# A graph kernel's message stage: the second linear map with the transposed edge features stationary and the weights moving

**Profile.** One profiled execution on the slowest core, in us unless ns is written; L12 is line 12 of the kernel. 1 busy time (PEld: TensorE's weight loads), 2 busy tenths in 40 slices (PEclk: granted clock), 3 DMA queues, 4 the chain that ended last, 5 costly groups with the idle time before them and its releaser, 6 DMA issues.

```text
span 6385.1 us, 227589 instructions
## 1 busy us (share of the span) xinstructions
PE 5967.2 (93%) x48182; PEld 4370.4 (68%) x48183; DVE 5501.1 (86%) x17614; ACT 3747.7 (59%) x12831; POOL 4714.7 (74%) x4057
## 2 busy tenths in 40 slices
PE   6899999999999988899999999999999999999976
PEld 5555555555555555567777777777777777777754
DVE  2899999999999989988888888888888888888878
ACT  2566666666666654456666666666666666666622
POOL 2777777777777755557777777777777777777778
PEclk8999999999999988899999999999999999999999
DMA  5889998888898864479999999999999999999998
GB/s 192 227 263 263 263 264 263 263 263 264 264 264 263 263 206 152 154 149 165 166 166 165 166 165 166 166 166 165 166 166 165 166 166 166 166 166 166 165 284 293
DMA packets 1269305, 1298.01 MB, mean 203 GB/s; under 512 B 220815, under 2 KB 1180560, under 8 KB 1269168
## 3 DMA queue, kind: packets, MB, share of 16 engines
q0 software_dynamic: 328176, 468.28, 46.5%
q1 hardware_dynamic: 941090, 829.29, 42.2%
HBM read 695.18 MB, written 601.74 MB: 203 GB/s over the span
## 4 chain that ended last, share of the span: by engine, by line
PE 54%; issue 3%; DVE 3%; POOL 2%; DMA 0%; ACT 0%; DVEq 0%; POOLq 0%; SPq 0%; ACTq 0%
PE PS L973 12%; PE PS L952 11%; PE PS L941 11%; PE PS L989 9%; PE PS L1003 6%; PE PS L1000 2%; PE PS L911 1%; POOL d_n L603 1%; DVE arena L1274 1%; PE PS L961 1%; DVE arena L1266 1%; POOL out L597 0%; DVE stat L1282 0%; PE PS L919 0%; PE PS L960 0%
## 5 line engine op out<-in xcount | busy, mean ns | idle before, releaser
L585 POOL DMA_INDIRECT part<-arena,c_idx x1664 | 2585.6, 1554 | 759.1 <-issue 708.2
L546 POOL DMA_INDIRECT big<-h_tab,big x1664 | 1632.0, 981 | 512.0 <-PE PS L864 244.6
L864 PE MATMUL PS<-big 128*128 128x260 f32 x3328 | 952.9, 409 | 162.5 <-DVE big L1171 156.9
L660 ACT ACTIVATE big<-PS,arena 128x128 f32<-128x128 f32 x1664 | 513.6, 359 | 667.0 <-PE PS L854 667.0
L1179 DVE TENSOR_TENSOR big<-big,PS 128x260 f32 x1664 | 699.8, 421 | 210.1 <-PE PS L864 152.8
L952 PE MATMUL PS<-arena 128*128 128x256 f32 x3328 | 869.2, 384 | 1.6 <-DVE arena L1340 1.3
L973 PE MATMUL PS<-arena,w2m 64*64 64x128 f32 (+2 forms) x13312 | 859.2, 316 | 0.0
L864 PEld LDWEIGHTS PS<-big 128*128 128x128 f32 x3328 | 563.8, 189 | 422.1 <-issue 227.0
L1316 DVE TENSOR_TENSOR arena<-PS,arena 128x384 f32<-128x384 f32 x832 | 463.7, 557 | 426.3 <-PE PS L989 413.7
L941 PE MATMUL PS<-ident,arena 128*128 128x128 f32 x4992 | 728.6, 282 | 1.2 <-DVE arena L1350 1.2
L730 ACT COPY arena<-PS 128x384 f32<-128x384 f32 x1664 | 722.0, 491 | 3.2 <-PE PS L941 3.2
(11 more groups left out here) (182 smaller groups left out, 11630.3 us busy)
## 6 DMA issues: line engine op xcount, KB each, us to landing
w_tab<-big SPq DMA_DIRECT2D x416, 520.0 KB
arena<-w_tab SPq DMA_DIRECT2D x1664, 130.0 KB
part<-arena SPq DMA_DIRECT2D x1664, 32.1 KB
ot_tab<-big SPq DMA_DIRECT2D x416, 128.0 KB
arena<-ot_tab SPq DMA_DIRECT2D x416, 128.0 KB
arena<-src_tab SPq DMA_DIRECT2D x416, 128.0 KB
arena<-part SPq DMA_DIRECT2D x392, 128.5 KB, 3.5
big<-h_tab,big POOLq DMA_INDIRECT x1664
```

Source lines behind the costliest of these rows:

```text
L546: pool.indirect_dma_start(hg[:, s, k, :], None, h_tab, bass.IndirectOffsetOnAxis(ap=sidx[:, s, k:k + 1], axis=0)).then_inc(s_hg[s], 16)
L585: pool.indirect_dma_start(part[q], bass.IndirectOffsetOnAxis(ap=c_idx[:, s, k:k + 1], axis=0), o_cmb[:, s, k, :], None, compute_op=ALU.add ...
L864: mm(PS[:, 2 + k % 2, 0:HW], oh[:, p, k, :], hg[:, p, k, :], start=True, stop=True).then_inc(s_agg, 1)
```

**Starting point.**

- Time, median of 3 runs: 6377.99 us (6374.91 to 6380.39)
- Span of the profiled execution: 6385.1 us
- TensorE products, busy: 5967.2 us, 93%
- TensorE weight loads, busy: 4370.4 us, 68%
- VectorE, busy: 5501.1 us, 86%
- ScalarE, busy: 3747.7 us, 59%
- GpSimd, busy: 4714.7 us, 74%
- Chain that ended last: TensorE 54%, issue 3%, VectorE 3%, GpSimd 2%

**Task.**

```python
w = h @ fc_w3 * (1.0 / np.sqrt(64.0))
wA, wB, wC, wD = jnp.split(w, 4, axis=1)
es = ys[dst]
ev = yv[dst]
m0a = wA * es * sh0
m0b = wD * jnp.einsum('eud,ed->eu', ev, sh1) * INV_SQRT3
m1a = wB[:, :, None] * es[:, :, None] * sh1[:, None, :]
m1b = wC[:, :, None] * ev * sh0[:, :, None]
mid_s = jnp.concatenate([m0a, m0b], axis=1)
mid_v = jnp.concatenate([m1a, m1b], axis=1)
ns = jax.ops.segment_sum(mid_s, src, num_segments=N)
nv = jax.ops.segment_sum(mid_v, src, num_segments=N)
...
os_ = ns @ w2_s * inv2 + sc_s
ov = jnp.einsum('nud,uv->nvd', nv, w2_v) * inv2 + sc_v
```

**Modification.** The second map now takes each transposed block of `midT` as stationary operand and moves the weights: one product of 64 columns for the scalar part and two of 128 columns for the vector parts, for each window. Its result comes out with edges on the partitions. `oT_sb`, ScalarE's copy into it and the five transposes back go away. The weights lie in `w2m` as five blocks of 64 columns, padded with zeros. The map stands at the end of TensorE's step and works on the windows of the step's own transposes, one step earlier than before; `o_sb` has two buffers; the PSUM banks are dealt out anew; ScalarE's small copies change places and VectorE's two operations on `o_v` act one step earlier.

```diff
--- before.py
+++ after.py
@@ -138,7 +138,7 @@
         rank = rank_i[:, :].bitcast(F32)
         rank_b = sb("rank_b", [P, 1], BF16)
         rank_top = sb("rank_top", [P, 1])
-        w2m = sb("w2m", [P, 3, MUL])
+        w2m = sb("w2m", [P, 5 * MUL])
         gfull = sb("gfull", [P, D])
         srcF = sb("srcF", [P, T])
         valid = sb("valid", [P, T], BF16)
@@ -258,8 +258,7 @@
         c_ot = cut(2 * GROUP * P // 2).bitcast(BF16).rearrange("p (s k e) -> p s k e", s=2, k=GROUP)
         mid = cut(2 * PAIR * 6 * MUL).rearrange("p (s k c u) -> p s k c u", s=2, k=PAIR, c=6)
         midT = cut(PAIR * 3 * P).rearrange("p (k c e) -> p k c e", k=PAIR, c=3)
-        oT_sb = cut(5 * P).rearrange("p (j e) -> p j e", j=5)
-        o_sb = cut(PAIR * D).rearrange("p (k d) -> p k d", k=PAIR)
+        o_sb = cut(2 * PAIR * D).rearrange("p (s k d) -> p s k d", s=2, k=PAIR)
         same = cut(TURN * PAIR * P).rearrange("p (s k e) -> p s k e", s=TURN, k=PAIR)
         o_cmb = cut(TURN * PAIR * OR).rearrange("p (s k d) -> p s k d", s=TURN, k=PAIR)
         evs = cut(PAIR * 3 * MUL).rearrange("p (k d u) -> p k d u", k=PAIR, d=3)
@@ -269,12 +268,11 @@
         c_d = sb("c_d", [P, TURN, PAIR])
         c_idx = sb("c_idx", [P, TURN, PAIR], I32)
         c_sh = sb("c_sh", [P, TURN, PAIR, 3])
-        Y_BANK, T_BANK, O_BANK, OT_BANK, SUM_BANK = (0, 1), (2, 3), 4, (5, 6), 7
-        oT = PS[:, 5:7, :].rearrange("p b n -> p (b n)")[:, P:6 * P].rearrange("p (j e) -> p j e", j=5)
-        OT_S, OT_A, OT_D = 0, 1, (3, 2, 4)
-        o_s = PS[:, T_BANK[1], 3 * P:4 * P]
-        o_v = PS[:, O_BANK, :].rearrange("p (j k u) -> p k j u", j=4, k=PAIR)
-        counts = PS[:, OT_BANK[1], 2 * P:2 * P + PAIR * 2].rearrange("p (k c) -> p k c", k=PAIR)
+        Y_BANK, T_BANK, V_BANK, SUM_BANK, S_BANK, COUNT_BANK = (0, 1), (2, 3), 4, 5, 6, 7
+        o_s = PS[:, S_BANK, 0:PAIR * MUL].rearrange("p (k u) -> p k u", k=PAIR)
+        o_v = PS[:, V_BANK, :].rearrange("p (k j u) -> p k j u", k=PAIR, j=4)
+        summed = PS[:, SUM_BANK, :].rearrange("p (k d) -> p k d", k=PAIR)
+        counts = PS[:, COUNT_BANK, 0:PAIR * 2].rearrange("p (k c) -> p k c", k=PAIR)
         c_num = sb("c_num", [P, TURN, PAIR, 2])
 
 
@@ -303,8 +301,8 @@
          s_bout, s_br, s_bmid, s_blo) = sems(
             "b", "rden t sum skip v m e elu s mv rstd x1 xp xT y out r mid lo")
         s_bin, s_bst = sems("b_in", slots), sems("b_st", slots)
-        (s_cy, s_csh, s_csame, s_cix, s_cpr, s_cmid, s_ccnt, s_cnum, s_cmt, s_cmT, s_coT, s_coTsb, s_co, s_cos, s_cov, s_cturn, s_csum, s_ccmb) = sems(
-            "c", "y sh same ix pr mid cnt num mt mT oT oTsb o os ov turn sum cmb")
+        (s_cy, s_csh, s_csame, s_cix, s_cpr, s_cmid, s_ccnt, s_cnum, s_cmt, s_cmT, s_co, s_cos, s_cov, s_cturn, s_csum, s_ccmb) = sems(
+            "c", "y sh same ix pr mid cnt num mt mT o os ov turn sum cmb")
         s_cw, s_add = sems("c_w", slots), sems("c_add", slots)
         s_cin, s_cpa = sems("c_in", "0 1"), sems("c_pa", "0 1")
         (s_dsum, s_ddeg, s_ddn, s_do, s_dsq, s_dms, s_drs, s_dn, s_dz, s_dmv, s_drstd, s_dout) = sems(
@@ -318,7 +316,7 @@
         HUGE, RANGE = 1e30, 60.0
         IN_RANGE = "both rows are clamped to their range where they are built"
         N_W_ATT = 2 + 2 * H
-        N_W = 2 + 8 + 3 + 2 * 6 + 4
+        N_W = 2 + 8 + 5 + 2 * 6 + 4
         NCH = NB // CHUNK
         xv = xT.rearrange("(k p) n -> p k n", p=P)
         x1b = x1_tab.rearrange("(b p) d -> b p d", p=P)
@@ -371,9 +369,10 @@
                 load(wm[MUL:P, 0, m, MUL:P], v_part)
                 load(wm[0:MUL, 1, m, 0:MUL], v_part)
                 load(wm[MUL:P, 1, m, MUL:P], v_part)
-            load(w2m[:, 0, :], w2_s)
-            load(w2m[:, 1, :], w2_v)
-            load(w2m[0:MUL, 2, :], w2_v[MUL:2 * MUL, :])
+            load(w2m[:, 0:MUL], w2_s)
+            load(w2m[0:MUL, MUL:2 * MUL], w2_v[0:MUL, :])
+            for half_no, to in ((1, 2), (0, 3), (1, 4)):
+                load(w2m[half_no * MUL:(half_no + 1) * MUL, to * MUL:(to + 1) * MUL], w2_v[MUL:2 * MUL, :])
             for i in range(2):
                 load(fc1[i * NBAS:(i + 1) * NBAS, i * MUL:(i + 1) * MUL], fc_w1)
                 load(fc2[i * MUL:(i + 1) * MUL, i * MUL:(i + 1) * MUL], fc_w2)
@@ -725,18 +724,23 @@
                 o = (s - 3) % TURN
 
                 def transposed(k):
-                    wait(act, s_coT, u - 1)
+                    wait(act, s_co, u - 1)
                     wait(act, s_cmt, PAIR * (u - 1) + k + 1)
                     a.copy(midT[:, k, :, :], PS[:, T_BANK[k], 0:3 * P].rearrange("p (c e) -> p c e", c=3)
                            ).then_inc(s_cmT, 1)
 
                 if there(u - 2):
-                    wait(act, s_coT, u - 1)
-                    wait(act, s_co, u - 2)
-                    a.copy(oT_sb[:, :, :], oT).then_inc(s_coTsb, 1)
+                    q = s % 2
+                    wait(act, s_co, u - 1)
+                    wait(act, s_csum, u - 3)
+                    a.copy(o_sb[:, q, :, 0:MUL], o_s).then_inc(s_cos, 1)
                 if there(u - 1):
                     transposed(0)
                     transposed(1)
+                if there(u):
+                    wait(act, s_cw[s], landed(u, s, PAIR))
+                    wait(act, s_cov, u - 3)
+                    a.copy(c_sh[:, s, :, :], wt[:, s, :, D + 1:D + 4]).then_inc(s_csh, 1)
                 if there(u - 3):
                     q = o % 2 * PAIR
                     wait(act, s_ccnt, u - 2)
@@ -745,16 +749,8 @@
                     wait_apart(act, s_cnum, u - 2)
                     for k in range(PAIR):
                         wait(act, s_add[q + k], 8 * (u - 3) - 8 * (o % 2) - 16 if there(u - 7) else 0)
-                    a.copy(o_cmb[:, o, :, 0:D], PS[:, SUM_BANK, :].rearrange("p (k d) -> p k d", k=PAIR))
+                    a.copy(o_cmb[:, o, :, 0:D], summed)
                     a.copy(o_cmb[:, o, :, D], c_num[:, o, :, 0]).then_inc(s_ccmb, 1)
-                if there(u - 2):
-                    wait(act, s_co, u - 1)
-                    wait(act, s_csum, u - 2)
-                    a.copy(o_sb[:, :, 0:MUL], o_s.rearrange("p (k u) -> p k u", k=PAIR)).then_inc(s_cos, 1)
-                if there(u):
-                    wait(act, s_cw[s], landed(u, s, PAIR))
-                    wait(act, s_cov, u - 3)
-                    a.copy(c_sh[:, s, :, :], wt[:, s, :, D + 1:D + 4]).then_inc(s_csh, 1)
 
             steps(act, NU, 0, 3, step_c)
 
@@ -935,8 +931,6 @@
                 def transpose_mid(k):
                     wait(pe, s_cmid, u)
                     wait(pe, s_cmT, PAIR * (u - 2) + k + 1)
-                    if k == 1:
-                        wait(pe, s_cos, u - 2)
                     for j in range(3):
                         last = nc.tensor.transpose(PS[:, T_BANK[k], j * P:(j + 1) * P],
                                                    mid[:, m % 2, k, 2 * j:2 * j + 2, :].rearrange("p c u -> p (c u)"),
@@ -949,8 +943,7 @@
                     wait(pe, s_csame, u - 2)
                     wait(pe, s_ccmb, u - 3)
                     for k in range(PAIR):
-                        last = mm(PS[:, SUM_BANK, k * D:(k + 1) * D], same[:, o, k, :], o_sb[:, k, :], start=True,
-                                  stop=True)
+                        last = mm(summed[:, k, :], same[:, o, k, :], o_sb[:, o % 2, k, :], start=True, stop=True)
                     last.then_inc(s_csum, 1)
 
                 def count():
@@ -961,20 +954,17 @@
                         last = mm(counts[:, k, 1:2], eq, rank_b[:, :], start=True, stop=True)
                     last.then_inc(s_ccnt, 1)
 
-                if there(u - 2):
-                    wait(pe, s_coTsb, u - 2)
-                    wait(pe, s_cnum, u - 3)
-                    for row, which, chunk, n_chunks, to in ((0, 0, 0, 1, OT_S), (0, 1, 1, 1, OT_A), (MUL, 1, 1, 2, OT_D[0]),
-                                                            (0, 2, 2, 1, OT_D[1])):
-                        rows_used = slice(row, P if which == 0 else row + MUL)
-                        for k in range(PAIR):
-                            if which == 0:
-                                wait(pe, s_cmT, PAIR * (u - 1))
-                            last = mm(oT[k * MUL:(k + 1) * MUL, to:to + n_chunks, :].rearrange("p j e -> p (j e)"),
-                                      w2m[rows_used, which, :],
-                                      midT[rows_used, k, chunk:chunk + n_chunks, :].rearrange("p c e -> p (c e)"),
-                                      start=True, stop=True, tile_position=(row, k * MUL))
-                    last.then_inc(s_coT, 1)
+                def second_map():
+                    wait(pe, s_cos, u - 1)
+                    wait(pe, s_cov, u - 1)
+                    for k in range(PAIR):
+                        wait(pe, s_cmT, PAIR * (u - 1) + k + 1)
+                        mm(o_s[:, k, :], midT[:, k, 0, :], w2m[:, 0:MUL], start=True, stop=True)
```

(34 more changed lines are left out.)

**Forecast.** The prediction took TensorE as the pace before, and the DMA engines' floor of about 3.79 us a step after: 0.19 x 832 = 160 us less, so 6215 us, range 6150 to 6310; faster 0.92.

**Outcome.** The kernel now needs 3.0% less time.

The changed kernel takes 6190.85 us (median of 4 runs, 6185.83 to 6203.84) against 6379.19 us for the kernel before in the same comparison: ratio 0.9704, 95% interval 0.9691 to 0.9718, 188 us less. Over 832 steps that is 0.226 us a step. It lies in the message stage: its first and last scatter-add start at 2774.0 and 6089.1 us before, and at 2768.0 and 5893.1 us after, which is 3.98 and 3.76 us a step.

A forecast was written before the change was run, and what follows sets the result against it.

The forecast's parts named there:

- TensorE sets the pace, 3.98 us a step: Message stage before the change: the chain of waits is TensorE alone, 3.98 us per two-window step, 832 steps some 3,310 us.
- the 1.56 us: TensorE time taken out of a step: old second map 0.95 us, transposes back 0.17 and 0.44 us.
- Twelve instructions of the new map at 0.11 to 0.12 us: New second map: six f32 products, two instructions each, 0.11 to 0.12 us apiece, 1.3 to 1.45 us a step.
- The strongest case for the other side: New map's weight loads do not hide: 0.19 us and more each, twelve 2.3 us, step 4.7, kernel 6,980; slower 0.05.
- TensorE would need 3.7 to 3.85 us: TensorE's message-stage step after the change: 1.56 us taken out, 1.3 to 1.45 us added.
- The DMA engines' share sets a floor of 3.79 us: Message stage: DMA engines busy for 0.95 of 3.98 us; if real work, their floor is 3.79 us a step.
- GpSimd's adds every 1.86 us, 3.72 us a step: Message stage: GpSimd, behind by a little, issued scatter-adds every 1.86 us, 3.72 us a step; it may take over.

**Why the prediction was right, and which step of it was not.**

The time, 6190.85 us, lies in the forecast range of 6150 to 6310 us and 24 us below the forecast 6215 us. The steps, one by one:

**TensorE sets the pace, 3.98 us a step.** Right for the kernel before, where it had no idle time in the stage. After the change it keeps its own pace of 3.70 us only in the first few hundred us of the stage; over the whole stage a step takes 3.76 us.

**The main cause of the gain.** A TensorE step went from 3.98 to 3.70 us, mainly because TensorE no longer changes the part of its array in use. Three such changes left every step with the old map (128x128 to 128x64, to 64x64, and back). Two runs measured what one costs: adding two changes to the new kernel, to 64 of the 128 rows and back, in one product, made its step 0.23 us longer (0.11 us each, 6336.5 us in all); taking one out of the old kernel, by padding its scalar product to the whole array, cost 0.080 us a step where the added columns alone are some 0.21 us by an estimate (0.13 us for the change of shape). At these prices the three are an estimated 0.33 to 0.39 us, more than the whole gain of 0.28 us. By that estimate the new map, 1.45 us for a map and transposes back of 1.56 us with two of the changes in it, would have won nothing if they had been free. No run took all three out of the old kernel. The prediction did not name this cause: it booked the 1.56 us with the idle time in it, and left the idle time of 0.15 us before the transposes of `mid` (0.81 us before, 0.66 us after) out of the sum. The Trainium skill states the mechanism, in "TensorEngine Tiling (Array Packing)", section "Key Properties": a change of tiling mode drains TensorE. The trace agrees: the weight loads stood idle for 0.17 to 0.18 us at each of the three places, and after the change for 0.5 us in 400 us.

**Twelve instructions of the new map at 0.11 to 0.12 us.** Right: 1.45 us, 0.12 us each in the mean, the upper end of the forecast; 0.11 us each behind the first. It is not the moving columns that pace the short ones. With the scalar products widened from 64 to 128 columns the map still took 1.45 us, and the kernel 6207 us (ratio 0.9717, 0.9701 to 0.9733, which overlaps 0.9704, 0.9691 to 0.9718). The strongest case for the other side, a load and a move in turn with 0.19 us for each, did not come. The Trainium skill says in "TensorE: Matmul & The Clock Gate", section "The mechanism", that a weight load overlaps products in flight only where their row groups differ, and also that a load into the background weight buffer is pulled ahead of them. In this trace all rows are in use, a load's record lasts 0.19 us, and the instructions come 0.11 us apart, so the loads do overlap what runs before them. That differs from the first statement, where the measurement decides, and agrees with the second.

**TensorE would need 3.7 to 3.85 us.** It needed 3.70 us, the lower edge, but not by this sum. Its terms, 3.98 - 1.56 + 1.3 to 1.45, give 3.72 to 3.87 us, and with the 1.45 us that the map took, 3.87 us. The 0.17 us between that and 3.70 us is a term that the sum put at nothing: 0.15 us is the idle in front of the transposes of `mid`, which went away too. That the figure fell inside the interval is luck in part.

**The DMA engines' share sets a floor of 3.79 us.** This is the step that failed, and the forecast of 6215 us rests on it; that it came close to the mean step of 3.76 us is luck. The argument took the DMA engines' busy share of 0.95, at 3.98 us a step 3.78 us, for work that can't be compressed. But the changed kernel ran 400 us at 3.70 us a step, below that floor, with a share of 0.98, and later at 3.77 us with 1.00; with half of each edge weight row left out the DMA moved 142 for 175 GB/s, its share fell to 0.96, and the kernel still took 6174.69 us, 16 us less; with half of the new map left out besides, the share was 0.93 and the kernel took 6201.39 us. So the busy share of the DMA engines times the step, 3.6 to 3.8 us in the changed kernel alone, is no fixed amount of work here.

**GpSimd's adds every 1.86 us, 3.72 us a step.** The prediction named them as something that may take over, and this is the limit that took over. In the changed kernel an add's record lasts 1.57 us in the mean with 0.31 us after it (3600 to 5600 us, 1063 adds in 2000 us), which is 1.88 us an add and 3.76 us a step:

```profile
L584 POOL DMA_INDIRECT part<-arena,c_idx x1063 | 1673.1, 1574 | 327.6 <-issue 191.1 <-DMA part<-arena,c_idx 52.5 <-ACT arena L753 45.9
```

With half of the new map left out, 0.67 us less for TensorE, the kernel took 6179.81 us, 11 us less, and GpSimd issued at nearly the same rate (1069 adds in those 2000 us). With the lighter loads of edge weights besides it took 6201.39 us. In each of these kernels the gap between two adds is 0.31 us in the mean, and the small differences in time follow the length of GpSimd's records. So of the 0.28 us x 832 = 233 us that TensorE gave, 188 us arrived; the other 45 us or so lie in the difference between TensorE's 3.70 us and GpSimd's 3.76 us. The forecast went wrong here only by 0.03 us a step, 24 us. Why some adds take 1.6 to 2.3 us rather than 1.55 us was not tried and stays open.

**What to carry to other kernels.**

Count how often a TensorE loop changes between the whole array and parts of it: idle stretches of the weight loads with "issue" as the releaser, at the same places in every step, are a sign of it (0.17 us of idle stood for a price of 0.11 to 0.13 us here), and a plainer map with more work in whole-array blocks can be the faster one. Before booking the gain of a faster engine, look for the second engine's shortest interval between its instructions: here 1.86 us an add, 3.72 us a step, stood in the trace of the old kernel where GpSimd caught up after a delay. A busy share of the DMA engines near 1 is no such floor until a run with less work for them says so.

**What the runs showed of the hardware.**

A change of the part of the array in use cost TensorE 0.11 us in the mean of two with no column more moved (0.08 us going to 64 rows, 0.14 us coming back), and an estimated 0.13 us in the old map. An f32 product with a full stationary block cost two instructions of 0.11 us each, with 64 or with 128 columns moving; with 256 columns it is two of 0.22 us (the sums of equal nodes, four instructions in 0.87 us). A load of such a block has a record of 0.19 us and overlaps the products before it. GpSimd issued an indirect add of 128 rows every 1.85 to 1.86 us at best, 1.55 us of record and 0.30 us between two.
